# Scores of two heads at once in two row tiles of TensorE, with q and k split into two fp32r parts

## The edit

q and k are kept in two fp32r parts instead of three bf16 parts, so that a head takes 48 rows, 4 rows of ALiBi and two of the maximum: 54 rows. Two heads lie in rows 0 to 63 and 64 to 127, and each pair of matmuls, one in each half, makes the scores of two heads. A ring entry holds up to 512 scores of each of two heads. The first pass's mask is added by matmuls of 64 rows; the second pass has none, and GpSimd sets the future elements of the exponentials to zero instead. All four groups are written out, with no loop. The weight chunks that are looked at on the side go through two buffers and are moved by SyncE's queue. The core of the diff:

```diff
-Q_PART = (0, 0, 1, 0, 2, 1)
-K_PART = (0, 1, 0, 2, 0, 1)
+Q_PART = (0, 0, 1)
+K_PART = (0, 1, 0)
 ALIBI = 4
 HEAD = 16
+HALF = 64
...
-        parts = sb("parts", [P, 4, 3, TB], BF16)
+        parts = sb("parts", [P, 4, 2, TB], F32R)
...
-                        nc.vector.tensor_sub(rest[:, m % 2], full[:, m % 2], parts[:, m, 0]).then_inc(step_done, 1)
-                        dve.wait_ge(step_done, 4 * MQK * i + 2 * n + 1)
-                        nc.vector.tensor_copy(parts[:, m, 1], rest[:, m % 2]).then_inc(step_done, 1)
-                        dve.wait_ge(step_done, 4 * MQK * i + 2 * n + 2)
-                        nc.vector.tensor_sub(parts[:, m, 2], rest[:, m % 2], parts[:, m, 1]).then_inc(parts_ready, 1)
+                        nc.vector.tensor_sub(parts[:, m, 1], full[:, m % 2], parts[:, m, 0].bitcast(F32)
+                                             ).then_inc(parts_ready, 1)
...
-    LEAD = 3
-    steps = [(p, tb, s) for p in range(2) for tb in range(NT) for s in range(SUB * (tb + 1))]
+def plan(NT, SUB, G):
+
+
+
+
+
+
+
+
+    LEAD = 4
+    steps = [(g, tb, s) for g in range(G) for tb in range(NT) for s in range(SUB * (tb + 1))]
...
-            for c in range(chunks[tb]):
+            for c in range(tb + 1):
                 for u in range(SUB):
-                    blocks = min(8, SUB * tb + u + 1 - 8 * c)
-                    heads = 4 if blocks <= 2 else 2 if blocks <= 4 else 1
-                    for j in range(0, 4, heads):
+                    blocks = SUB if c < tb else u + 1
+                    for slots in ((0, 1),) if blocks <= 2 else ((0,), (1,)):
                         if late and late[0][0] == len(ring):
                             ring.append(("turn", late.pop(0)[1]))
-                        last = (c, u, j + heads) == (chunks[tb] - 1, SUB - 1, 4)
-                        ring.append(("unit", (p, tb, u, j, heads, c, blocks, last)))
-            late.append((len(ring) + 3, NT * p + tb))
+                        last = (c, u, slots[-1]) == (tb, SUB - 1, 1)
+                        ring.append(("unit", (g, tb, u, slots, c, blocks, last)))
+            late.append((len(ring) + 3, NT * g + tb))
...
-        Qs = sb("Qs", [P, NT, 4, TB], BF16)
+        Qs = sb("Qs", [P, NT, 2, TB], F32R)
...
-        max_psum = ps("max_psum", [P, 2, 2 * TB], F32)
+        w_stage = sb("w_stage", [P, 2, F], F32)
+
+        max_psum = ps("max_psum", [P, 2, 2, TB], F32)
...
         def load_q(sp, g, c):
 
-            sp.dma_start(Qs[0:ALIBI, c], dram["alibi_q"].rearrange("(g j) r (n t) -> g n r j t", j=4, t=TB)[g, c]
-                         ).then_inc(q_loaded[c], DMA)
-            for n, part in enumerate(Q_PART):
-                src = dram["parts"][part].rearrange("(a g j d) (n t) -> a g n d j t", a=2, j=4, d=D, t=TB)
-                sp.dma_start(Qs[ALIBI + n * D:ALIBI + (n + 1) * D, c], src[0, g, c]).then_inc(q_loaded[c], DMA)
-
-        def load_k(sp, g, p, c):
-            for n, part in enumerate(K_PART):
-                src = dram["parts"][part].rearrange("(a g j d) (n t) -> a g n d j t", a=2, j=4, d=D, t=TB)
-                sp.dma_start(Ks[ALIBI + n * D:ALIBI + (n + 1) * D, p, c], src[1, g, c]).then_inc(k_loaded[p][c], DMA)
+            for half in range(2):
+                at = HALF * half
+                src = dram["alibi_q_rows"].rearrange("(g s h) r (n t) -> g h n r s t", s=2, h=2, t=TB)
+                sp.dma_start(Qs[at:at + ALIBI, c].bitcast(F32), src[g, half, c]).then_inc(q_loaded[c], DMA)
+                for n, part in enumerate(Q_PART):
+                    src = dram["parts"][part].rearrange("(a g s h d) (n t) -> a g h n d s t", a=2, s=2, h=2, d=D, t=TB)
+                    row = at + ALIBI + n * D
+                    sp.dma_start(Qs[row:row + D, c].bitcast(F32), src[0, g, half, c]).then_inc(q_loaded[c], DMA)
+
+        def load_k(sp, g, c):
+            for half in range(2):
+                for n, part in enumerate(K_PART):
+                    src = dram["parts"][part].rearrange("(a g s h d) (n t) -> a g h n d s t", a=2, s=2, h=2, d=D, t=TB)
+                    row = HALF * half + ALIBI + n * D
+                    sp.dma_start(Ks[row:row + D, g % 2, c].bitcast(F32), src[1, g, half, c]
+                                 ).then_inc(k_loaded[g % 2][c], DMA)
...
+            def ring_entry(r):
...
+                g, tb, u, slots, c, blocks, _ = what
+                if (u, slots[0], c) == (0, 0, 0):
+                    pe.wait_ge(q_loaded[tb], Q_DMAS * DMA * (g + 1))
+                    pe.wait_ge(k_loaded[g % 2][tb], K_DMAS * DMA * (g // 2 + 1))
+                w, diag = blocks * P, c == tb
+                for n, slot in enumerate(slots):
+                    at = n * (TB // len(slots))
+                    for half in range(2):
+                        rows = slice(HALF * half, HALF * half + QK_ROWS)
+                        mm = nc.tensor.matmul(max_psum[:, r % 2, half, at:at + w], Qs[rows, tb, slot, u * P:(u + 1) * P],
+                                              Ks[rows, g % 2, c, slot, 0:w], start=True, stop=not diag)
+                    for part in range(2 if diag else 0):
+                        for half in range(2):
+                            rows = slice(HALF * half, HALF * (half + 1))
+                            mm = nc.tensor.matmul(max_psum[:, r % 2, half, at + w - P + HALF * part:at + w],
+                                                  mask_rows[rows, part], mask_cols[rows, part, HALF * part:P],
+                                                  start=False, stop=part == 1)
                 mm.then_inc(ring_ready, 1)
...
-            def score_tile(i, n, j):
-
-                p, tb, s = steps[n]
+            def score_pair(n, slot):
+
+                g, tb, s = steps[n]
                 skip = max(0, s - SUB * tb) * P
-                e = 4 * n + j
-                out = score_psum[:, e % SLOTS, 0:TB - skip]
-                diag = s >= SUB * tb
-                pe.wait_ge(exp_done, NTILE * i + e + 1)
-                mm = nc.tensor.matmul(out, Ks[0:ROWS, p, s // SUB, j, (s % SUB) * P:(s % SUB + 1) * P],
-                                      Qs[0:ROWS, tb, j, skip:TB], start=True, stop=not diag)
-                if diag:
-                    mm = nc.tensor.matmul(out[:, 0:P], future[:], ident[:], start=False, stop=True)
-                mm.then_inc(scores_ready, 1)
-
-            def weigh(i, n):
-
-                p, tb, s = steps[n]
+                for half in range(2):
+                    e = 4 * n + 2 * slot + half
+                    rows = slice(HALF * half, HALF * half + ROWS)
+                    pe.wait_ge(exp_done, e + 1)
+                    nc.tensor.matmul(score_psum[:, e % SLOTS, 0:TB - skip],
+                                     Ks[rows, g % 2, s // SUB, slot, (s % SUB) * P:(s % SUB + 1) * P],
+                                     Qs[rows, tb, slot, skip:TB], start=True, stop=True).then_inc(scores_ready, 1)
+
+            def weigh(n):
+
+                g, tb, s = steps[n]
                 skip = max(0, s - SUB * tb) * P
                 if s == 0:
-                    pe.wait_ge(acc_copied, NTB * i + NT * p + tb + 1)
+                    pe.wait_ge(acc_copied, NT * g + tb + 1)
                 if s == SUB * tb:
-                    pe.wait_ge(v_loaded[tb], DMA * (2 * i + p + 1))
-                pe.wait_ge(exp_done, NTILE * i + 4 * n + 4 + SLOTS)
+                    pe.wait_ge(v_loaded[tb], DMA * (g + 1))
+                if s >= SUB * tb:
+                    pe.wait_ge(masked, SUB * (NT * g + tb) + s - SUB * tb + 1)
+                else:
+                    pe.wait_ge(exp_done, 4 * n + 4 + SLOTS)
...
+            for r in ring_at[0]:
+                ring_entry(r)
+            for n in range(NSTEP):
+                g, tb, s = steps[n]
+                if s == 0:
+                    k = NT * g + tb
+                    pe.wait_ge(max_loaded[k % 4], 2 * DMA * (k // 4 + 1))
+                for slot in range(2):
+                    score_pair(n, slot)
+                    if slot == 0 and n >= LAG:
+                        weigh(n - LAG)
+                    if n or slot:
+                        for r in ring_at[2 * n + slot]:
+                            ring_entry(r)
+            for n in range(NSTEP - LAG, NSTEP):
+                weigh(n)
...
-                nc.vector.reduce_max(chunk_max[:, tb, first:first + heads, u, c],
-                                     max_psum[:, r % 2].rearrange("p (h k) -> p h k", h=heads)[:, :, 0:blocks * P],
+                g, tb, u, slots, c, blocks, last = what
+
+                nc.vector.reduce_max(chunk_max[:, tb, :, slots[0]:slots[-1] + 1, u, c],
+                                     max_psum[:, r % 2].rearrange("p h (s k) -> p h s k", s=len(slots))[:, :, :, 0:blocks * P],
                                      AX_X).then_inc(ring_free, 1)
...
+            def hide_future(n):
+
+                first = 4 * n % PSLOTS
+                pool.wait_ge(exp_done, 4 * n + 4 + SLOTS)
```

(233 more changed lines are left out.)

84 lines of the change are left out of this document (41 added, 43 removed).

## What the kernel has to compute

```python
B, T, C = x.shape            # 1, 4096, 256
H = 16                       # D = C // H = 16
qkv = x @ W_attn + b_attn
q, k, v = jnp.split(qkv, 3, axis=-1)
...
att = jnp.einsum('bhtd,bhsd->bhts', q, k) / jnp.sqrt(jnp.asarray(D, x.dtype))
att = att + _alibi_causal_mask(T, H, x.dtype)[None]
att = jax.nn.softmax(att, axis=-1)
y = jnp.einsum('bhts,bhsd->bhtd', att, v)
...
x = _layernorm(x + y @ W_proj + b_proj)
x = _layernorm(x + ffn(x))   # 256 -> 1024 (gated) -> 1024 -> 1024 -> 256
```

## Baseline

| what | us |
|---|---|
| median of 3 runs | 2580.0 (2577.97 to 2580.73) |
| span of the profiled execution | 2579.7 |
| TensorE matmul busy | 2444.1 (95%) |
| VectorE busy | 1705.2 (66%) |
| ScalarE busy | 1480.8 (57%) |
| GpSimd busy | 88.8 (3%) |

### Profiler output for the unedited kernel

One profiled execution on the slowest core, in us unless ns is written; L12 is line 12 of the kernel. 1 busy time (PEld: TensorE's weight loads), 2 busy tenths in 40 slices (PEclk: granted clock), 3 DMA queues, 4 the chain that ended last, 5 costly groups with the idle time before them and its releaser, 6 DMA issues. The chain is left out here.

```text
span 2579.7 us, 43324 instructions
## 1 busy us (share of the span) xinstructions
PE 2444.1 (95%) x13794; PEld 1173.9 (46%) x13794; DVE 1705.2 (66%) x1975; ACT 1480.8 (57%) x2820; POOL 88.8 (3%) x145
## 2 busy tenths in 40 slices
PE   8799999999999988999999999999799999999998
PEld 4333333333333313333333333332288888888886
DVE  6688888877887606888887787884154355435542
ACT  4246666676777683666667677777544333433342
POOL 0000000000000000000000000000000000000000
PEclk9789999999999997999999999999899999999999
DMA  8760001004100003100100201020220000000000
GB/s 250 224 158 28 28 28 28 28 18 122 47 28 28 3 10 104 55 28 28 28 1 28 78 26 38 5 87 5 107 86 8 25 33 30 11 24 33 8 8 9
DMA packets 98007, 123.93 MB, mean 48 GB/s; under 512 B 12704, under 2 KB 75552, under 8 KB 97824
## 3 DMA queue, kind: packets, MB, share of 16 engines
q1 hardware_dynamic: 83680, 85.64, 11.8%
q0 software_dynamic: 9536, 27.53, 3.2%
q10 hardware_dynamic: 4608, 8.39, 0.9%
HBM read 76.17 MB, written 45.09 MB: 47 GB/s over the span
## 5 line engine op out<-in xcount | busy, mean ns | idle before, releaser
L534 DVE TENSOR_REDUCE chunk_max<-max_psum 128x1 f32<-128x1024 f32 (+5 forms) x1120 | 1247.5, 1158 | 368.0 <-PE max_psum L431 193.3
L508 ACT ACTIVATE probs<-score_psum 128x512 f32<-128x512 f32 (+3 forms) x2304 | 1150.9, 564 | 589.4 <-PE score_psum L443 326.1
L427 PE MATMUL max_psum<-Ks,Qs 100*128 100x512 bf16 (+3 forms) x2304 | 673.0, 373 | 57.3 <-DVE chunk_max L534 34.0
L443 PE MATMUL score_psum<-Qs,Ks 102*128 102x512 bf16 (+3 forms) x2304 | 704.1, 365 | 17.2 <-ACT probs L508 15.6
L459 PE MATMUL y_psum<-probs,Vs 128*32 128x512 f32 (+3 forms) x4608 | 576.1, 572 | 7.1 <-DMA Vs<-v_ones_dram 5.7
L427 PEld LDWEIGHTS max_psum<-Ks,Qs 100*128 100x128 bf16 x2304 | 180.1, 99 | 523.2 <-DVE chunk_max L534 259.6
L443 PEld LDWEIGHTS score_psum<-Qs,Ks 102*128 102x128 bf16 x2304 | 216.4, 98 | 431.8 <-ACT probs L508 263.4
L819 PE MATMUL hid_psum<-hid_hi,w_late 128*128 128x512 f32 x1024 | 406.5, 397 | 0.0
L819 PE MATMUL hid_psum<-hid_lo,w_late 128*128 128x512 f32 x1024 | 404.5, 395 | 0.0
L967 DVE TENSOR_TENSOR hid_lo<-full_f,hid_hi 128x512 fp32r<-128x512 f32 x192 | 134.9, 702 | 270.9 <-ACT hid_hi L887 269.9
L885 ACT ACTIVATE full_f<-hid_psum,scales 128x512 f32<-128x512 f32 x128 | 88.2, 689 | 311.6 <-PE hid_psum L819 287.1
(11 more groups left out here) (68 smaller groups left out, 1124.9 us busy)
## 6 DMA issues: line engine op xcount, KB each, us to landing
parts_dram<-parts SPq DMA_DIRECT2D x32, 384.0 KB, 4.3
Qs<-parts_dram SPq DMA_DIRECT2D x192, 64.0 KB
Ks<-parts_dram SPq DMA_DIRECT2D x192, 64.0 KB, 3.3
w_stage<-ffn_w_dram POOLq DMA_DIRECT2D x22, 512.0 KB, 3.8
ffn_w_copy_dram<-w_stage POOLq DMA_DIRECT2D x22, 512.0 KB, 3.4
v_ones_dram<-v_ones SPq DMA_DIRECT2D x32, 256.0 KB, 4.8
Vs<-v_ones_dram SPq DMA_DIRECT2D x32, 256.0 KB, 5.1
yT_dram<-acc ACTq DMA_DIRECT2D x32, 256.0 KB, 2.1
```

What stands on the lines that cost most here:

```text
L427: mm = nc.tensor.matmul(max_psum[:, r % 2, at:at + w], q_block, Ks[0:QK_ROWS, p, (8 * c + b) // SUB, first + h, 0:w], start=True, stop=not ...
L443: mm = nc.tensor.matmul(out, Ks[0:ROWS, p, s // SUB, j, (s % SUB) * P:(s % SUB + 1) * P], Qs[0:ROWS, tb, j, skip:TB], start=True, stop=not ...
L508: nc.scalar.activation(probs[:, e % PSLOTS, 0:TB - skip], score_psum[:, e % SLOTS, 0:TB - skip], ACT.Exp).then_inc(exp_done, 1)
L534: nc.vector.reduce_max(chunk_max[:, tb, first:first + heads, u, c], max_psum[:, r % 2].rearrange("p (h k) -> p h k", h=heads)[:, :, 0:bloc ...
```

## A guess before measuring

TensorE, without gaps, bounded the step; after the change VectorE's 2.36 us was the floor. 528 full exponentials x 0.33 us gave 174 us less, plus a few microseconds at the seam, up to 15 lost first: about 2400 us, 2310 to 2530.

## Timing with the edit

Run time went up by 4.3%.

The changed kernel takes 2693.4 us (median of 4 runs, 2679.8 to 2696.1) beside 2580.4 us for the kernel before: a ratio of 1.0428, 95% interval 1.0404 to 1.0453. It is 113 us slower; the forecast was 180 us faster.

The account below looks back on a forecast made before the run.

Parts of the forecast that it names:

- where I had put 2.5: Full attention step: from 2.83 us to 2.5 us, not 2.36, because TensorE works in order between maximum buffers and score slots.
- The sum: Score matmuls of a step: eight become four side-by-side pairs, so TensorE loses about 0.85 us and needs some 2.0 us.
- its doubtful term: Weight loads of a pair, 188 ns each: if one after the other, pair 0.38 us, step about 2.7, time near 2510.
- TensorE's own work set the step: Attention step before the change: TensorE has no gap in its 2.83 us, while ScalarE and VectorE show idle time.
- VectorE's 2.36 us as the floor: Attention step after the change: two maxima, keeping their elements, take 2.36 us on VectorE; behind it ScalarE's 2.06.
- the stall on slots handed out in twos: Score slots, if row tiles do not overlap: TensorE stalls, step 2.95 us, kernel 2645 us; chance of slower 0.16.
- up to 15 us for the first part: First part, before attention: it stores a third more bytes and may lose up to 15 us.
- the few microseconds I gave it: Seam between groups of heads: written-out groups add a few microseconds there.

Follow-up runs that it names:

- the filler: Two more pairs of score matmuls a step, read by nobody, added in the last block of the changed kernel: 2645.17 us, ratio 1.0247 to the kernel before.

## Afterwards

### Why the prediction was wrong

I forecast 2400 us, faster; the kernel took 2693 us, slower. Two things made the difference. The time that TensorE saved did not shorten the step (four tiles of scores, their exponentials and one weighing of V), which stayed at 2.84 us where I had put 2.5. And the rearrangement added four losses that the kernel before did not have: half clock in the last block, a stall at each of two seams (the passage from one group of heads to the next), and one behind attention.

**The pairs do overlap (right).** The sum let two row tiles of fp32r run side by side at the price of one, and held the two weight loads of a pair as its doubtful term. Two matmuls took 0.40 to 0.50 us and two loads 0.19 us, as much as one of each. The Trainium skill, in "TensorEngine Tiling (Array Packing)", Key Properties, says "Different tiles can execute LdWeights and Matmul in parallel". This trace agrees, by those 0.19 us.

**The step did not get shorter (the step of the prediction that failed first).** I held that TensorE's own work set the step, took VectorE's 2.36 us as the floor once that work shrinks, and put 2.5 us. The step measured 2.84 us, as before. What sets it is a loop between TensorE and ScalarE: a pair needs two of three score slots, its second tile waits for an exponential of the pair before, and the weighing, a ring entry (scores of the first pass, for the maxima) and the next pair stand behind that tile in TensorE's order. In the kernel after, one turn of it is 1.00 us of weighing, 0.33 of a ring entry, 0.44 from the first score to its exponential, 0.52 of that exponential, 0.13 to the load of the waiting tile and 0.43 from there to the next weighing: 2.85 us. The trace of the kernel before holds the same loop, with weighings that start at 761.20 and 764.03 us and exponentials from 763.06 us:

```profile
762.20 0.60 PE L427 MATMUL max_psum<-Ks,Qs 100*128 100x512 bf16 x2
...
762.64 0.81 PE L443 MATMUL score_psum<-Qs,Ks 102*128 102x512 bf16 x3
...
763.71 0.10 PEld L443 LDWEIGHTS score_psum<-Qs,Ks 102*128 102x128 bf16 x1 [0.32 <-ACT probs L508]
```

There it is 1.00 + 0.44 + 0.42 + 0.52 + 0.13 + 0.32 = 2.83 us, the whole step. TensorE showed no gap between its matmuls, but the loop was as long as its work, so taking work away could not shorten the step by more than it shortened the loop. Inside the loop the change took 0.11 us from the ring entry (0.44 to 0.33), and gave 0.11 back between the waiting tile and the weighing (0.32 to 0.43). In the last block of the kernel before, where no entry stands in the loop, TensorE did wait for ScalarE, and the step was 2.39 us, 0.44 shorter:

```profile
1820.23 1.06 PE L459 MATMUL y_psum<-probs,Vs 128*32 128x512 f32 x8
...
1822.31 0.39 PE L443 MATMUL score_psum<-Qs,Ks 102*128 102x512 bf16 x1 [0.26 <-ACT probs L508]
...
1822.62 1.07 PE L459 MATMUL y_psum<-probs,Vs 128*32 128x512 f32 x8
```

The loop of the kernel before is read from its trace; no run of it was tried with another order. That of the kernel after was tried: with the ring entries alone moved out of it, and the same work, the step was 2.61 us and the kernel 2605.1 us, 88 us less. A step of the same 2.61 us with VectorE idle, in a last block kept busy with unused matmuls, shows that the maxima do not set it. The prediction named the stall on slots handed out in twos, but only beside row tiles that fail to overlap; here it came with tiles that do.

**The clock in the last block (left out; the largest single loss against before).** When the ring has ended, a step holds only the scores and the weighing. Before, the granted clock stood at 1.00, 2.4 GHz, in this stretch, and the last block took 75.7 us; with half the score passes the clock fell to 0.50, 1.2 GHz, and the block took 125.5 us. With two unused pairs of matmuls a step added to it, the clock was 0.94, the block 83.4 us and the kernel 48 us faster. Work taken from TensorE cost time here. The Trainium skill, in "TensorE: Matmul & The Clock Gate", Part 1, puts it that "the default state is throttled, and activity releases the throttle"; this run agrees in that added activity alone raised 0.50 to 0.94.

The clock was lower ahead of the last block too. From 200 to 250 us it was 0.64, where the kernel before had 1.00, and over the whole execution 0.911 against 0.98. What this costs outside the last block was not tried.

```profile
200.00:250.00 50.00, 45.96 (x245) 18.23 (x241) 33.63 (x33) 23.64 (x49) 3.65 (x6) 0.64 0.08 25
```

**SyncE's queue (left out).** The change moved the weight chunks from GpSimd's queue to SyncE's, behind 48 transfers of k at a seam, and left the loads for the next part behind the last block's wait. That cost 23 us at each of two seams and 27 us behind attention (a wait of 30.5 us where 3.9 stood). With the queue's order alone changed, the kernel took 2622.2 us, 71 us less.

**The start and the written-out groups (mis-sized).** The first exponential came 22.6 us later (127.8 to 150.4 us): 7.3 us because the loads of k came later, behind a third more stored bytes (the first ring matmul starts at 117.2 instead of 109.9 us), the rest, as the code and the traces read, because the ring works one block further ahead before the first step; of it the first block gives 11.6 us back. I had put up to 15 us for the first part. Writing the groups out was worth more than the few microseconds I gave it. Before, the first group of each loop iteration took 457 and 456 us, the second 414 and 393, since the ring had to start anew; the third group fell from 456.1 to 437.8 us although it holds a stall of 23 us. These are readings of the two traces and were not tried by themselves.

**The account.** Between the two profiled spans: start +22.6, the four groups +4.3, +18.6, -18.3 and +56.3 (49.8 of it the last block), behind the last exponential +27.7, together +111.2 us. The main cause of the outcome is that the saving went into a wait on the score slots and left the step at 2.84 us, while the half clock in the last block and the queue's order added about 120 us (50 + 2 x 23 + 27). With the loop's ring entries moved, the filler and the new queue order together, the kernel took 2488.8 us, 92 us less than the kernel before (2488.8 against 2580.4), so the change as a whole does pay once these are gone; what the row tiles alone give was not tried. Against the forecast 89 us are still missing. A step of 2.61 instead of 2.5 us is 46 of them (420 steps x 0.11); the rest was not taken apart, and the granted clock of that run was still 0.953. A fourth score slot was not tried either.

### What to carry to other kernels

Before counting a saving on the engine that is full, follow the loop of slots through the next engine and back, in the trace before the change: what stands in program order between a freed slot and the next tile can be the step's length, however little that engine has to do. When matmuls are taken out, look at the stretches that have the fewest of them, and price them at half clock as well: here the last block went from 75.7 to 125.5 us. When a transfer moves to another queue, ask what stands in front of it there, above all bursts at the seams.

### What the runs showed of the hardware that was not expected

- The granted clock stood at 0.50 for the whole stretch from 1800 to 1930 us although TensorE's records cover 121.25 of its 130 us; of 1803 to 1925 us it waited 8.0 us, in 30 waits of at most 0.4 us. Records at half clock are longer (a weighing 1.94 us instead of 1.06), so a high busy share does not show that the clock is up.

```profile
1800.00:1930.00 130.00, 121.25 (x405) 32.65 (x404) 0.00 (x0) 66.35 (x135) 3.64 (x6) 0.50 0.01 3
```

- GpSimd's mask of four tiles took 633 ns, 128 times, and TensorE waited for it 1.5 us in all (3 times): two steps ahead was far enough here.
- 48 transfers took SyncE's queue 22.4 us to issue, 0.47 us each (22.37 / 48), and that alone is the length of the seam's stall.
